# Expert products of one transformer layer: plain fp32 weights and a summed read-back

## The edit

The expert products become plain fp32 matmuls on weights, rows and hidden values that are not split. The weights go straight from memory into their places, with no buffer and no work of ScalarE and GpSimd; the loads of the eight experts are issued once the attention's buffers are free, and the expert tiles wait for all of them. Each gathered row now holds 514 numbers: the normed row, its batch's gb and the token's two gates. VectorE picks the gate of an expert row and scales the product by gate and gb as it leaves PSUM, in place of ScalarE's copy. The rows are scattered as before, read back per batch into a buffer for all blocks, summed with two VectorE additions per batch and stored. The stores of the normed rows are issued from ScalarE's queue, and five row buffers replace three. The diff is cut: buffers, semaphores, and the functions that are only taken out are left out.

```diff
-HIDP = HID + 1
-UPC = 2 * KT * HIDP
+UPC = 2 * KT * HID
...
-EARLY = 12
+EARLY = NBLK - 4
+ROWBUFS = 5
+RW = 2 * E + TOPK
...
     mod_rows = nc.dram_tensor("mod_rows", (B, 4 * E), f32).ap()
-    h2_rows = nc.dram_tensor("h2_rows", (TOK, E), f32).ap()
     y_rows = nc.dram_tensor("y_rows", (TOPK * TOK, E), f32).ap()
+    h2_rows = nc.dram_tensor("h2_rows", (TOK, RW), f32).ap()
...
+        def weights_of(e):
+
+            return w_shared[:, :] if e == 0 else w_all[:, (e - 1) * WC:e * WC]
+
+        def weights_count(e):
+
+            return 16 * (2 + (e * HID + HID - 1) // P - e * HID // P + 1)
...
+            def weights(e):
+                mine = weights_of(e)
+                for t in range(e * HID // P, (e * HID + HID - 1) // P + 1):
+                    first, last = max(e * HID, t * P), min(e * HID + HID, t * P + P)
+                    sp.dma_start(mine[:, 0:UPC].rearrange("p (s n) -> p s n", n=HID)[:, :, first - e * HID:last - e * HID],
+                                 wff[t, :, 0:2 * KT * P].rearrange("p (s n) -> p s n", n=P)
+                                 [:, :, first - t * P:last - t * P], allow_slow_non_contiguous=last - first == 1
+                                 ).then_inc(w_in[e], 16)
+                down = wff.rearrange("t p n -> (t p) n")[e * HID:e * HID + NHC * HC, 2 * KT * P:].rearrange(
+                    "(c p) n -> p c n", p=HC)
+                for part in (slice(0, HC - 2), slice(HC - 2, HC)):
+                    sp.dma_start(mine[part, UPC:WC].rearrange("p (c n) -> p c n", c=NHC), down[part]).then_inc(w_in[e], 16)
+
+            weights(0)
...
+            sp.wait_ge(gb_in, 16)
+            for b in range(B):
+                sp.dma_start(h2_rows[b * T:(b + 1) * T, E:2 * E].rearrange("(n p) e -> p n e", p=P),
+                             gb_bc[:, b:b + 1, :].broadcast_to([P, NB, E])).then_inc(gb_kept, 16)
...
             def shared_rows(i):
                 blk = shared_block(i)
-                sp.wait_ge(h2_kept, 16 * (blk // NB + 1))
-                if i >= 3:
-                    sp.wait_ge(rows_t, i - 2)
-                sp.dma_start(rows[i % 3][:, :], h2_rows[blk * P:(blk + 1) * P, :]).then_inc(row_in[i % 3], 16)
...
+                sp.wait_ge(h2_kept[blk // NB], 16)
+                if i >= ROWBUFS:
+                    if shared_block(i - ROWBUFS) is None:
+                        sp.wait_ge(y_scaled, i - ROWBUFS + 1)
+                    else:
+                        sp.wait_ge(rows_t, i - ROWBUFS + 1)
+                sp.dma_start(rows[:, i % ROWBUFS, 0:E], h2_rows[blk * P:(blk + 1) * P, 0:E]).then_inc(row_in[i % ROWBUFS], 16)
+
+            sp.wait_ge(normed, GROUPS)
+            for e in range(NEXP, 0, -1):
+                weights(e)
+            sp.wait_ge(lg_mm, B)
+            for i in range(EARLY - 3):
                 shared_rows(i)
...
+            sp.wait_ge(routed, B)
+            sp.dma_start(h2_rows[:, 2 * E:RW].rearrange("(n p) k -> p n k", p=P), gk[:, :, :]).then_inc(gates_kept, 16)
+            for i in range(EARLY - 3, EARLY):
+                shared_rows(i)
             for i in range(EARLY + NTILE, TILES):
                 shared_rows(i)
...
+            for i in range(3):
+                sp.wait_ge(y_sent[(EARLY + NTILE - 1 - i) % 3], 16 * sends(EARLY + NTILE - 1 - i))
+            for b in range(B):
                 for k in range(TOPK):
...
+                    sp.dma_start(y_in[:, k, b * NB:(b + 1) * NB, :], y_rows[k * TOK + b * T:k * TOK + (b + 1) * T, :]
+                                 .rearrange("(n p) e -> p n e", p=P)).then_inc(y_back[b], 16)
+            for b in range(B):
+                sp.wait_ge(out_ready, b + 1)
+                sp.dma_start(out[b * T:(b + 1) * T, :].rearrange("(n p) e -> p n e", p=P),
+                             x_sb[:, b * NB:(b + 1) * NB, :]).then_inc(out_sent, 16)
+            sp.wait_ge(out_sent, 16 * B)
...
             def fetch(i):
                 j = i - EARLY
-                pool.wait_ge(rows_t, i - 2)
-                pool.indirect_dma_start(out=rows[i % 3][:, :], out_offset=None, in_=h2_rows,
+                if shared_block(i - ROWBUFS) is None:
+                    pool.wait_ge(y_scaled, i - ROWBUFS + 1)
+                else:
+                    pool.wait_ge(rows_t, i - ROWBUFS + 1)
+                pool.indirect_dma_start(out=rows[:, i % ROWBUFS, :], out_offset=None, in_=h2_rows,
                                         in_offset=bass.IndirectOffsetOnAxis(from_row[:, j:j + 1], 0),
-                                        ).then_inc(row_got[i % 3], 16)
+                                        ).then_inc(row_got[i % ROWBUFS], 16)
 
             def send(i):
                 j = i - EARLY
-                pool.wait_ge(y_kept, j + 1)
+                pool.wait_ge(y_scaled, i + 1)
                 pool.indirect_dma_start(out=y_rows, out_offset=bass.IndirectOffsetOnAxis(to_row[:, j:j + 1], 0),
                                         in_=y_sb[i % 3][:, :], in_offset=None, bounds_check=TOPK * TOK - 1,
                                         oob_is_err=False).then_inc(y_sent[i % 3], 16)
...
+            for i in range(EARLY - ROWBUFS, TILES):
+                if i < EARLY:
+                    fetch(i + ROWBUFS)
                 if shared_block(i) is not None:
-                    if i < EARLY:
-                        add_shared(i)
+                    add_shared(i)
                 else:
                     send(i)
...
+            act.wait_ge(wo_ready, B)
...
                 for stage, late in ((keep_heads, 0), (exp_logits, 2), (keep_rows, 1)):
                     if 0 <= slot - late < B and (stage, slot) != (keep_heads, 1):
+                        if stage is keep_rows:
+                            act.wait_ge(xn2_ready, NB * (slot - late) + NB)
+                            act.dma_start(h2_rows[(slot - late) * T:(slot - late + 1) * T, 0:E].rearrange(
+                                "(n p) e -> p n e", p=P), xn[(slot - late) % 2][:, :, :]).then_inc(h2_kept[slot - late], 16)
                         stage(slot - late)
...
             def up(i, base, side):
                 n = 1 + side
                 if side == 0:
-                    pe.wait_ge(hT_hi_done, i + 1)
+                    pe.wait_ge(hT2_done, i + 1)
                     if i:
                         pe.wait_ge(sil_done, i)
                 elif i:
                     pe.wait_ge(hh_done, i)
-                o = bank(n, slice(0, HIDP))
-                hi, lo = hT_hi[i % 2], hT_lo[i % 2]
                 for kt in range(KT):
-                    at = (side * KT + kt) * HIDP
-                    mm(o, hi[:, kt, :], base(0, at, HIDP, P), kt == 0, False)
-                    mm(o, hi[:, kt, :], base(1, at, HIDP, P), False, False)
-                if side == 0:
-                    pe.wait_ge(hT_lo_done, i + 1)
-                for kt in range(KT):
-                    at = (side * KT + kt) * HIDP
-                    last = mm(o, lo[:, kt, :], base(0, at, HIDP, P), False, kt == KT - 1)
+                    last = mm(bank(n, slice(0, HID)), hT2[i % 2][:, kt, :], base((side * KT + kt) * HID, HID, P),
+                              kt == 0, kt == KT - 1)
                 last.then_inc(v3_mm if side else u_mm, 1)
...
             def down(i, base):
-                pe.wait_ge(hid_hi_done, i + 1)
+                pe.wait_ge(hid_done, i + 1)
                 if i:
-                    by_dve, by_act = y_done(i)
-                    pe.wait_ge(y_scaled, by_dve)
-                    if by_act:
-                        pe.wait_ge(y_kept, by_act)
-                o = bank(4, slice(0, E))
-                hi, lo = hid_hi, hid_lo
+                    pe.wait_ge(y_scaled, i)
                 for c in range(NHC):
-                    mm(o, hi[0:HCS[c], c, :], base(0, UPC + c * E, E, HCS[c]), c == 0, False)
-                    mm(o, hi[0:HCS[c], c, :], base(1, UPC + c * E, E, HCS[c]), False, False)
-                pe.wait_ge(hid_lo_done, i + 1)
-                for c in range(NHC):
-                    last = mm(o, lo[0:HCS[c], c, :], base(0, UPC + c * E, E, HCS[c]), False, c == NHC - 1)
+                    last = mm(bank(4, slice(0, E)), hid[0:HCS[c], c, :], base(UPC + c * E, E, HCS[c]),
+                              c == 0, c == NHC - 1)
                 last.then_inc(y_mm, 1)
 
             bases = {}
...
             def base_of(i):
                 if shared_block(i) is not None:
-                    return lambda half, at, n, part: w_shared[0:part, half, at:at + n]
+                    return lambda at, n, part: w_shared[0:part, at:at + n]
                 j = i - EARLY
                 if j == 0:
                     pe.wait_ge(own_known, 1)
-                    pe.wait_ge(w_lo_ready, len(UNITS))
-                start = pe.value_load(own_tab[0:1, j:j + 1], min_val=0, max_val=(NEXP - 1) * 2 * WC)
-                return lambda half, at, n, part: w_all[0:part, ds(start + (half * WC + at), n)]
+                    for e in range(1, EXPERTS):
```

(165 more changed lines are left out.)

167 lines of the change are left out of this document (34 added, 133 removed).

## The program it belongs to

```python
    shared = jax.nn.silu(x @ sw1.T) * (x @ sw3.T) @ sw2.T
    probs = jax.nn.softmax(x @ wr.T, axis=-1)
    top_p, top_i = jax.lax.top_k(probs, K)                      # K = 2 of E = 8
    top_p = top_p / jnp.sum(top_p, axis=-1, keepdims=True)
    gates = jnp.sum(jax.nn.one_hot(top_i, E) * top_p[..., None], axis=-2)
    u = jnp.einsum('bsd,ehd->bseh', x, ew1)                     # d = 256, h = 341
    v = jnp.einsum('bsd,ehd->bseh', x, ew3)
    eo = jnp.einsum('bseh,edh->bsed', jax.nn.silu(u) * v, ew2)
    ffn = shared + jnp.einsum('bsed,bse->bsd', eo, gates)       # then x + gb * ffn
```

## Where the time went without the edit

| | before |
|---|---|
| median of three runs | 747.09 us (741.76 to 747.60) |
| profiled execution, its own time | 741.2 us |
| span of the profile | 739.4 us |
| TensorE busy | 597.9 us (81%) |
| VectorE busy | 465.4 us (63%) |
| ScalarE busy | 361.5 us (49%) |
| GpSimd busy | 334.3 us (45%) |
| mean granted TensorE clock | 0.894 |

### One profiled run, no edit

How to read it: one execution, slowest core, us unless ns; L and a number is a source line. 1 busy time by engine, 2 the same in 40 slices (tenths; PEclk the granted TensorE clock), 3 DMA queues, 4 the chain that set the end, 5 groups by cost and what they waited for, 6 DMA issues and landing times.

```text
span 739.4 us, 13195 instructions
## 1 busy us (share of the span) xinstructions
PE 597.9 (81%) x4510; PEld 416.1 (56%) x4510; DVE 465.4 (63%) x1001; ACT 361.5 (49%) x686; POOL 334.3 (45%) x472
## 2 busy tenths in 40 slices
PE   2793799999999999999987646663899999999400
PEld 2451344545545454554545536563899999999300
DVE  5651858888888888888866667264444433443521
ACT  0442157777777777777771213433334444444210
POOL 6201015555555555555574332456465555552321
PEclk9996669999999999999999765877799999999855
DMA  8043331111111111111010333434222222221343
GB/s 271 1 137 134 100 123 50 51 51 51 51 51 51 50 52 50 50 51 51 26 35 1 114 109 107 124 119 130 75 60 78 71 68 68 79 67 43 100 128 113
DMA packets 39039, 58.05 MB, mean 78 GB/s; under 512 B 4828, under 2 KB 27227, under 8 KB 38976
## 3 DMA queue, kind: packets, MB, share of 16 engines
q1 hardware_dynamic: 33824, 45.51, 19.6%
q0 software_dynamic: 3744, 9.31, 4.2%
q10 hardware_dynamic: 1408, 2.39, 0.9%
HBM read 43.67 MB, written 14.04 MB: 78 GB/s over the span
## 4 chain that ended last, share of the span: by engine, by line
PE 63%; DVE 12%; DMA 9%; POOL 4%; ACT 4%; SPq 3%; issue 3%; POOLq 0%; DVEq 0%; ACTq 0%
PE ps L911 39%; PE ps L962 11%; DVE mx L1332 5%; DMA w_raw<-wff_in 4%; POOL w_all L511 3%; PE ps L904 3%; PE ps L1152 2%; DMA y_in<-y_rows 2%; PE ps L968 2%; DMA k_parts<-qk_part 1%; PE ps L935 1%; PE ps L1122 1%; DVE xn L1251 1%; SPq L337 1%; ACT w_all L678 1%
## 5 line engine op out<-in xcount | busy, mean ns | idle before, releaser
L686 ACT ACTIVATE probs<-ps 128x512 f32<-128x512 f32 x320 | 185.8, 595 | 76.7 <-PE ps L911 67.2
L1332 DVE TENSOR_REDUCE mx<-ps 128x4 f32<-128x512 f32 (+2 forms) x192 | 192.2, 1041 | 32.5 <-PE ps L911 32.5
L911 PE MATMUL ps<-q_x,k_x 75*128 75x384 bf16 (+3 forms) x512 | 119.3, 307 | 1.1 <-ACT probs L686 0.7
L911 PE MATMUL ps<-k_x,q_x 72*128 72x384 bf16 (+3 forms) x512 | 106.5, 311 | 3.4 <-DVE mx L1332 1.1
L962 PE MATMUL ps<-probs,v_all 128*32 128x512 f32 (+3 forms) x1024 | 89.3, 445 | 0.0
L536 POOL TENSOR_TENSOR o_ss<-o_ss,minus_half 128x8 f32<-128x8 f32 x32 | 52.5, 1641 | 79.8 <-DVE o_ss L1370 79.8
L1517 DVE TENSOR_TENSOR hT_lo<-ps,hT_hi 128x256 fp32r<-128x256 f32 x55 | 23.4, 425 | 88.8 <-ACT hT_hi L766 88.8
L530 POOL TENSOR_SCALAR_AFFINE_SELECT probs<-probs 128x512 f32<-128x512 f32 x128 | 78.8, 625 | 0.0
L511 POOL TENSOR_TENSOR w_all<-w_raw,w_all 128x512 fp32r<-128x512 f32 (+15 forms) x37 | 44.2, 1204 | 70.4 <-ACT w_all L678 70.4
L911 PEld LDWEIGHTS ps<-k_x,q_x 72*128 72x128 bf16 x512 | 40.5, 100 | 44.2 <-issue 15.6
L911 PE MATMUL ps<-w_all,hT_hi 128*128 x312 | 64.9, 330 | 0.0
(11 more groups left out here) (180 smaller groups left out, 1044.8 us busy)
## 6 DMA issues: line engine op xcount, KB each, us to landing
q_x<-q_parts SPq DMA_DIRECT2D x32, 288.0 KB
w_raw<-wff_in SPq DMA_DIRECT2D x32, 256.0 KB
k_x<-k_parts SPq DMA_DIRECT2D x32, 144.0 KB
y_in<-y_rows SPq DMA_DIRECT2D x16, 256.0 KB, 3.0
q_parts<-qk_part SPq DMA_DIRECT2D x24, 128.0 KB
x_sb<-x_in SPq DMA_DIRECT2D x4, 512.0 KB, 7.2
h_rows<-xn SPq DMA_DIRECT2D x4, 512.0 KB, 3.9
rows<-h_rows SPq DMA_DIRECT2D x16, 128.0 KB, 2.5
```

The lines of the kernel that those rows point to most:

```text
L686: act.activation(probs[par][:, k, :], bank(ring(f"S{k}")), ACT.Exp).then_inc(exp_done, 1)
L911: return pe.matmul(o, lhsT, rhs, start=start, stop=stop, skip_group_check=True)
L1332: return dve.tensor_reduce(mx[:, n, c], src, AX.X, ALU.max).then_inc(max_done, 1)
```

## Measured

New time over old: 0.9537, so faster.

The changed kernel takes 711.27 us (709.11 to 712.41, four runs) where the kernel before takes 746.40 us (741.76 to 747.60, four runs): a ratio of 0.9537, 95% interval 0.9488 to 0.9586. The span of the profile falls from 739.4 to 710.6 us, and the mean granted clock rises from 0.894 to 0.933.

What follows compares the result with a forecast made beforehand. The prediction took TensorE to bound the kernel from 532 to 692 us. Its terms, +22 - 5 - 14 - 29 = -26 us, took 747 to about 721 us, between 703 and 742.

Steps and rivals of the forecast that it cites:

- The shared tiles beside the weights: Twelve shared tiles before the expert tiles: 49 us plus 15 us of routing stalls, 64 in place of 78, 14 us less.
- The second norm: Stage before the shared tiles: GpSimd and ScalarE lose the splitting, so norms no longer wait; 5 us of 74 less.
- A tile: Tiles with plain fp32 products on TensorE: 4.05 us each in place of 3.53 us, 22 us more over 43 tiles.
- The tail: Read-back at the end: issued during the last four shared tiles, 18 us in place of 47, 29 us less.
- The weight transfer as the risk: Load queue before the shared rows: small pieces at twice mean cost land weights at about 547 us, time about 757 us.

## Looking back

### Why the prediction was right in sum, and where its steps missed

The prediction named 721 us (703 to 742); measured were 711.27 us against 746.40 us. That the sum came out near is partly luck, as gains and costs were both underrated: 48 us of gains were forecast and 74 us measured, 22 us of costs forecast and 45 us measured, in the two profiled executions (739.4 and 710.6 us from the first to the last instruction).

The main cause is that the experts' weights no longer pass through two small buffers. With that staging alone put back into the changed kernel, its loads in their old form and order, the time is 751.44 us, which is 1.0127 (1.0080 to 1.0174) of the kernel before: without this part the change gains nothing. It is worth 40 us by the times and 44 us by the ratios to the kernel before. The second part is the tail, from the last tile's scaling to the end, 36.0 us shorter in the profiles. Against both stand 30.1 us in the stage of the expert tiles, nearly all for plain fp32 matmuls, and 9 to 11 us for a wait that the change added early on.

**The shared tiles beside the weights: predicted 14 us less, measured 29.1 us less.** The mechanism was right, the term mis-sized. Before the change the stage ran from 453.2 to 537.3 us, 84.1 us, where the prediction took 78; and it allowed 15 us of stalls for the routing beside twelve tiles, where the changed stage measured 55.0 us, 5.2 us more than twelve tiles of 4.15 us. Most of the cost was a wait and not the splitting as work. With the weights staged again through four buffers in place of two, GpSimd was no less busy in the stage (45.2 against 41.8 us), and yet the stage fell from 84.2 to 61.4 us and the time from 751.44 to 724.36 us, as ScalarE's waits for loads fell from 43.9 to 12.0 us. The 13 us between 724.36 and 711.27 us may be the rest of that wait or the work; no run parts them. The granted clock of the stage rose along, from 0.75 before the change to 0.94 after it.

**The second norm: predicted 5 us less, measured 8.9 us less.** From the first output projection to the last logits the kernel before took 64.7 us and the changed one 55.8 us. With the weights staged through two buffers the same stretch took 67.8 us, with four 61.3 us: the staging between the norm's steps did delay them, and two more buffers took away about half of the delay.

**A tile: predicted 4.05 us, measured 4.15 us.** The records of 341 columns took 2.30 us and those of 256 columns 1.30 us, as forecast. The five transposes took 0.55 us, as they had before the change (0.22 and 0.33 us), and not the 0.4 us that the prediction took for them; its own terms add up to 4.0 us. Over 43 tiles 0.62 us more than the old 3.53 us are 26.7 us; the stage grew by 30.1 us. Of the other 3.4 us, 1.2 us are one wait of TensorE for gathered rows; the rest is not taken apart. The Trainium skill (FP8 and Floating Point Precision, TensorE Precision Notes) gives true fp32 four passes through the array. The trace fits that at about one cycle for a column and pass: the four products of 341 columns took 2.30 us at a granted clock of 1.00 (2.4 GHz), 4.05 cycles a column. Against the three single passes of before it is a factor of 1.22 and not 4/3, as those cost more than one cycle: twelve of 342 columns took 1.89 us, 1.11 cycles a column each.

**The tail: predicted 29 us less, measured 36.0 us less.** The reads do run beside the last shared tiles, and the store and two additions per batch leave 11.3 us. What the prediction did not see is why the old tail was so long: a pair was added to the tokens, and its buffer freed, only after work on the next pair, so that two buffers carried one load at a time, 5.9 us per pair. With the read-back in pairs but without this lag the tail was 24.8 us (723.75 us in all), with the lag 36.1 us (735.07 us); the 11.2 us left to the old 47.3 us stay open. The trace before shows 0.9 us of ScalarE's in each period (5.9 us against 5.0 us with the lag alone), and no run put the work of ScalarE and GpSimd on the pairs back.

**What the prediction left out: 12.6 us ahead of the first output projection.** The rows of gb are written into the row table from the queue that also loads each attention group's queries and maxima. That queue issues in order: in the trace it waited for gb to land, issued four stores of 512 KB, and only then sent the second group's maxima, at 103.85 us and not at about 94.5 us. TensorE waited 10.4 us. With the stores moved behind the first four groups, and nothing else, the kernel took 700.00 us, 0.9410 of before against 0.9537 of the changed kernel, and the projection began 10.9 us earlier. The other 1.7 us of the 12.6 us are within what executions differ by at the start, as the last section shows.

**The weight transfer as the risk: it did not come true.** The prediction priced each of some 17,700 pieces at 0.0686 us, and twice that as a bad case, which its own terms put at about 755 us and not at the 757 us that it names. From 410 to 460 us the queue moved 18,912 packets in 83.3% of 16 x 50 us, 0.035 us each, half the price. The last load was issued at 452.2 us, and the first shared rows, behind it on the queue, were there 2.4 us after their issue at 455.7 us. They are issued only after the last logits now, so 4.2 us and not 1.7 us pass from these to the first shared tile. The Trainium skill (DMA: Bandwidth & Descriptors, Specifications) names 512 bytes as the least transfer at full rate; here the mean packet of 479 bytes (9.05 MB) moved at 13.6 GB/s per engine, that of the whole program before, 1,345 bytes, at 19.6 GB/s, so the direction agrees; more than the direction two such mixed means cannot show.

### What to carry to other kernels

When data pass through a few small buffers and several engines, look at who waits for the load and for how long before blaming the work: here two more buffers were worth 27 of the 40 us that the staging cost, with the work of the engines as it was. A new transfer on an in-order queue costs what everything behind it waits, so look up which load the critical engine needs next and put the new one after it. And two buffers here overlapped only when one was freed before the work on the other began: the period of a pair was 3.0 us so and 5.0 us otherwise, and it can be read from the starts of the loads.

### What was not expected of the hardware

The low clock near the start lasted longer in some executions than in others, and that did not go with the early wait. From 1.9 us ahead of the attention's first product on its weights, 20 us had a granted clock of 0.72 in the changed kernel, where TensorE had waited 10.4 us, and of 0.72 with the stores of gb moved, where it had not waited. The columns are the stretch, its length, the busy time of TensorE's matmuls, its weight loads, VectorE, ScalarE and GpSimd, the granted clock, the DMA share and GB/s; the changed kernel, then with the stores moved:

```profile
110.00:130.00 20.00, 18.55 (x129) 8.00 (x130) 9.73 (x19) 10.34 (x18) 4.11 (x8) 0.72 0.11 36
```

```profile
99.00:119.00 20.00, 19.93 (x135) 8.52 (x134) 12.76 (x25) 11.39 (x20) 5.25 (x11) 0.72 0.13 43
```

The same 20 us had 0.87 in the kernel before, without the wait, and 0.87 with the read-back put into pairs, a program that is the changed kernel up to there and had a wait of 9.8 us:

```profile
107.60:127.60 20.00, 18.55 (x155) 8.68 (x156) 11.73 (x21) 12.48 (x22) 5.65 (x11) 0.87 0.12 44
```

From that product to the first output projection 287.5 and 287.6 us passed in the first two, and 284.7 us in each of the other two. So nearly 3 of the 12.6 us by which the projection came later are this difference and not the wait. These are single executions, and what sets it is not shown.

And plain fp32 was dearer than three single passes by only a fifth in these products: 0.575 us for a product of 341 columns against 3 x 0.157 us.
